# Gated network: combining weights multiplied in by GpSimd from a spread copy

### What is the reference?

```python
score = sigmoid(xn @ gate_w.T)                    # 16 experts
w = score where it is among the top 4, else 0
w = w / sum(w)
h_e = silu(xn @ e_win[e]) * (xn @ e_vin[e])       # every expert e
y = sum_e w[:, e] * (h_e @ e_wout[e]) + (silu(xn @ ws_in) * (xn @ vs_in)) @ ws_out
x = x + tanh(g_ffn[0]) * y
```

### What does the change do?

The selector matmul, its banks and the split of the weights into three bf16 parts go. The weights are transposed in f32, copied to SBUF (experts x 512 tokens), written by DMA to a DRAM scratch, and read back by DMA with a partition broadcast, as 128 x 8 x 512 f32 for a group. GpSimd multiplies each routed chunk's product by its part of that tile. Transposes, logits and routing run two groups ahead, and the first two groups are prepared before the first product. The gate and up results have three banks each.

```diff
-        w.select = k.weight(w.stage, p + "select", [3 * E, routed, P], BF16)
+        w.spread = k.scratch(p + "spread", [2, E, TILE])
...
-    G, U, C, Y, MISC = (0, 1), (2, 3), (4, 5), 6, 7
-    LINKS = {0: 12, 2: 26}
+    G, U, Y, MISC = (0, 1, 2), (3, 4, 5), 6, 7
+    LINKS = {0: 7, 2: 21}
     MARK = -2.0
     PAD = -1.0
+    STEPS = (0, 1, 5)
...
+        per = w.E // w.routed
+        rows = P // per
+
+        def body(g, has_prev, has_next):
+            N, through = f.G0 + g.n, w.spread[g.u]
+            done = f.spread_in(g) - 16 * (1 + per)
+            sp.wait_ge(s["combT"], N + 1)
+            wait(sp, s["spread"], done)
+            sp.dma_start(through, f.combT[g.u]).then_inc(s["spread"], 16)
+            sp.wait_ge(s["spread"], done + 16)
+            wait(sp, s["h"], f.W0 + (g.n - 1) * w.routed)
+            for e in range(per):
+                source = through.rearrange("(c e) t -> e c t", e=per)[e]
+                sp.dma_start(f.spread[g.u][e * rows:(e + 1) * rows], source.partition_broadcast(rows)).then_inc(s["spread"], 16)
+
+        k.over_groups(w.stage, body)
+
+    def spread_in(f, g):
+
+        return f.S0 + 16 * (1 + f.w.E // f.w.routed) * (g.n + 1)
...
+    def ring3(f, g, c):
+
+        return (g.n * f.w.chunks + c) % 3
...
-                out = misc.bitcast(BF16)
                 pe.wait_ge(s["comb"], N + 1)
                 for t in range(T):
-                    last = pe.transpose(out[0:f.wide, t * P:(t + 1) * P], f.comb3[g.u][:, t, :], k.ident_b[:])
+                    last = pe.transpose(misc[0:w.E, t * P:(t + 1) * P], f.comb[g.u][:, t, :], k.ident[:])
                 last.then_inc(s["combT_mm"], 1)
...
         def up(g, c):
-            m, i = f.C0 + g.n * CH + c, f.par(g, c)
+            m, i = f.C0 + g.n * CH + c, f.ring3(g, c)
             if c == 0:
                 pe.wait_ge(s["low"], f.G0 + g.n + 1)
-            wait(pe, s["silu"], m - 1)
+            wait(pe, s["silu"], m - 2)
             product(k.bank(f.G[i]), f.gate_h[:, c, :], f.gate_l[:, c, :], g).then_inc(s["gate"], 1)
-            wait(pe, s["h"], m - 1)
+            wait(pe, s["prod"], m - 2)
             product(k.bank(f.U[i]), f.up_h[:, c, :], f.up_l[:, c, :], g).then_inc(s["up"], 1)
-            if c < R:
-                if c == 0:
-                    pe.wait_ge(s["combT"], f.G0 + g.n + 1)
-                pe.matmul(k.bank(f.C[i]), w.select[:, c, :], f.combT[g.u], start=True, stop=True).then_inc(s["weight"], 1)
 
         def down(g, c):
             m = f.C0 + g.n * CH + c
             if c == 0:
                 wait(pe, s["added"], f.G0 + g.n)
-            pe.wait_ge(s["h"], m + 1)
+            if c < R:
+                pe.wait_ge(s["h"], f.W0 + g.n * R + c + 1)
+            else:
+                pe.wait_ge(s["prod"], m + 1)
...
-                if c in (1, 3, 6) and has_next:
-                    prepare(g.next(), (1, 3, 6).index(c))
+                if c in f.STEPS and k.two_ahead(g):
+                    prepare(g.next().next(), f.STEPS.index(c))
...
-        for step in range(3):
-            prepare(k.first(w.stage), step)
+        for g in (k.first(w.stage), k.first(w.stage).next()):
+            for step in range(3):
+                prepare(g, step)
...
-                act.activation(f.combT[g.u], misc.bitcast(BF16)[0:3 * w.E, 0:TILE], ACT.Copy).then_inc(s["combT"], 1)
+                if g.n > 1:
+                    act.wait_ge(s["spread"], f.spread_in(g.prev().prev()))
+                act.activation(f.combT[g.u], misc[0:w.E, :], ACT.Copy).then_inc(s["combT"], 1)
 
         def silu(g, c):
-            m, i = f.C0 + g.n * CH + c, f.par(g, c)
+            m = f.C0 + g.n * CH + c
             act.wait_ge(s["gate"], m + 1)
-            wait(act, s["h"], m - 1)
-            act.activation(f.gated[i], k.bank(f.G[i]), ACT.Silu).then_inc(s["silu"], 1)
+            wait(act, s["prod"], m - 1)
+            act.activation(f.gated[f.par(g, c)], k.bank(f.G[f.ring3(g, c)]), ACT.Silu).then_inc(s["silu"], 1)
...
+        def weigh(g, c):
+            m = f.C0 + g.n * CH + c
+            if c == 0:
+                pool.wait_ge(s["spread"], f.spread_in(g))
+            pool.wait_ge(s["prod"], m + 1)
+            wait(pool, s["down"], m - f.ring + 1)
+            pool.tensor_tensor(f.h[c % f.ring], f.prod[c % 2], f.spread[g.u][:, c, :], ALU.mult).then_inc(s["h"], 1)
+
+        def body(g, has_prev, has_next):
+            for c in range(R):
+                weigh(g, c)
+                if c == CH - 3 and g.n + 3 < g.count:
+                    k.ln_rstd(pool, Group(g.n + 3, g.count, g.base), L0 + g.n + 3)
...
-        def split(link, g):
-
-            u = g.u
-            c3 = [f.comb3[u][:, :, j * E:(j + 1) * E] for j in range(3)]
-            link(dve.tensor_copy(c3[0], f.comb[u]))
-            link(dve.tensor_tensor(f.part[u], f.comb[u], c3[0], ALU.subtract))
-            link(dve.tensor_copy(c3[1], f.part[u]))
-            link(dve.tensor_tensor(f.part[u], f.part[u], c3[1], ALU.subtract))
-            dve.tensor_copy(c3[2], f.part[u]).then_inc(s["comb"], 1)
...
-                dve.tensor_tensor(f.prod[i], f.gated[i], k.bank(f.U[i]), ALU.mult).then_inc(s["prod"], 1)
-                dve.wait_ge(s["prod"], f.W0 + g.n * R + c + 1)
-                dve.wait_ge(s["weight"], f.W0 + g.n * R + c + 1)
-                wait(dve, s["down"], m - f.ring + 1)
-                dve.tensor_tensor(f.h[c % f.ring], f.prod[i], k.bank(f.C[i]), ALU.mult).then_inc(s["h"], 1)
+                wait(dve, s["h"], f.W0 + g.n * R + c - 1)
+                out = f.prod[c % 2]
             else:
                 wait(dve, s["down"], m - f.ring + 1)
-                dve.tensor_tensor(f.h[c % f.ring], f.gated[i], k.bank(f.U[i]), ALU.mult).then_inc(s["h"], 1)
+                out = f.h[c % f.ring]
+            dve.tensor_tensor(out, f.gated[i], k.bank(f.U[f.ring3(g, c)]), ALU.mult).then_inc(s["prod"], 1)
...
-                if c == 0 and has_next:
-                    k.ln_stats(dve, g.next(), L0 + g.next().n)
                 hidden(g, c)
-                if c == 0 and has_next:
-                    k.ln_apply(dve, g.next(), L0 + g.next().n, f.xn)
+                if g.n + 3 < g.count:
+                    later = Group(g.n + 3, g.count, g.base)
+                    if c == CH - 3:
+                        k.ln_stats(dve, later, L0 + later.n)
+                    elif c == CH - 1:
+                        k.ln_apply(dve, later, L0 + later.n, f.xn)
                 if c == 1 and has_prev:
                     residual(g.prev())
-                if has_next:
-                    if c == 2:
-                        parts(g.next())
-                    if w.layer == 0 and c == 4:
-                        route_top(g.next())
-                    if w.layer == 2 and c == 3:
-                        route_distance(g.next())
-                    if w.layer == 2 and c == 4:
-                        route_zone(g.next())
+                if c == 2 and has_next:
+                    parts(g.next())
+                if c == 3 and k.two_ahead(g):
+                    route_top(g.next().next())
...
+        first, second = k.first(w.stage), k.first(w.stage).next()
+        k.ln_stats(dve, second, L0 + 1)
+        k.ln_apply(dve, second, L0 + 1, f.xn)
+        if w.layer == 0:
+            route_top(first)
+        else:
+            route_distance(first)
+            route_zone(first)
         weight_parts()
-        parts(k.first(w.stage))
+        parts(first)
         if w.layer == 0:
-            route_top(k.first(w.stage))
```

More of the change, by code:

```diff
@@ L152, in weight, with scratch @@
         return t
+    def scratch(k, name, shape):
+        return k.nc.dram_tensor(name, shape, F32).ap()
     def row(k, stage, name, parts):
@@ L1131, in __init__ @@
         f.max8, f.top = k.two(T, 8), k.two(T, 8)
-        f.cw, f.comb, f.part = k.two(T, E), k.two(T, E), k.two(T, E)
+        f.cw, f.comb = k.two(T, E), k.two(T, E)
         f.sum, f.inv = k.two(T), k.two(T)
-        f.wide = 3 * E if 3 * E <= 32 else 72
-        f.comb3 = k.two(T, f.wide, dt=BF16)
-        f.combT = k.two(TILE, parts=3 * E, dt=BF16)
+        f.combT, f.spread = k.two(TILE, parts=E), k.two(w.routed, TILE)
         f.inh, f.dist, f.zone, f.zw, f.fb = (k.two(T, E) for _ in range(5))
@@ L1144, in __init__ @@
         if before is None:
-            f.s = k.sems("f02_", "high_w xnT high low logits score exps route dist comb combT_mm combT gate up weight silu prod h down added")
-            f.G0 = f.C0 = f.W0 = f.R0 = 0
+            f.s = k.sems("f02_", "high_w xnT high low logits score exps route dist comb combT_mm combT spread gate up silu prod h down added")
+            f.G0 = f.C0 = f.W0 = f.R0 = f.S0 = 0
         else:
@@ L1150, in __init__ @@
             f.G0, f.C0, f.W0, f.R0 = n, n * b.chunks, n * b.routed, n * f.LINKS[b.layer]
+            f.S0 = before.spread_in(k.last(b.stage))
     def sync(f, sp):
-        k, w = f.k, f.w
+        k, w, s = f.k, f.w, f.s
         k.begin(sp, w.stage)
```

(50 more changed lines are left out.)

### What did one profiled run look like?

The page is one execution under the profiler, slowest core; times in us unless marked ns, Lnnn a source line. Parts: engine busy times, 40 slices in busy tenths (PEclk is TensorE's granted clock), DMA queues, the critical chain, the costliest instruction groups (busy, mean ns, idle before and its releaser), DMA issues.

```text
span 2236.2 us, 48345 instructions; the slowest of 8 cores (2214.8 to 2236.2 us)
## 1 busy us (share of the span) xinstructions
PE 1980.3 (89%) x19652; PEld 1459.0 (65%) x19652; DVE 1549.4 (69%) x3905; ACT 1056.8 (47%) x1598; POOL 442.9 (20%) x506
## 2 busy tenths in 40 slices
PE   5999999699999997999999999999973768678699
PEld 3666666577777775777777777777742335455498
DVE  3777776577767766877777777777738768657544
ACT  2555555333333333666666666666641534324321
POOL 2122121000000002222223222223212016213100
PEclk9999999699999998999999999999985876585599
DMA  6000000000000000000000000000000000000100
GB/s 192 9 8 11 8 8 6 23 1 1 1 1 1 1 1 9 6 6 4 4 5 4 4 4 7 4 4 1 2 1 38 0 17 1 19 12 1 38 1 10
DMA packets 15399, 26.71 MB, mean 12 GB/s; under 512 B 4677, under 2 KB 10676, under 8 KB 14668
## 3 DMA queue, kind: packets, MB, share of 16 engines
q1 hardware_dynamic: 14084, 23.27, 3.4%
q10 hardware_dynamic: 1096, 0.37, 0.1%
HBM read 23.10 MB, written 0.52 MB: 11 GB/s over the span
## 4 chain that ended last, share of the span: by engine, by line
PE 47%; DVE 20%; ACT 7%; issue 4%; POOL 1%; DMA 0%; DVEq 0%; SPq 0%; POOLq 0%; ACTq 0%
PE psum L1211 8%; PE psum L1188 3%; PE psum L1189 3%; PE psum L1190 3%; PE psum L1622 3%; DVE sb_arena L1893 3%; PE psum L2338 3%; PE psum L1203 2%; PE psum L789 2%; PE psum L1556 2%; DVE sb_arena L1941 2%; PE psum L1604 2%; PE psum L1558 2%; PE psum L1557 2%; PE psum L2057 2%
## 5 line engine op out<-in xcount | busy, mean ns | idle before, releaser
L1824 POOL TENSOR_TENSOR sb_arena<-sb_arena 128x1024 f32<-128x1024 f32 x64 | 122.5, 1915 | 485.9 <-DVE sb_arena L1900 485.9
L1262 ACT ACTIVATE sb_arena<-psum 128x512 f32<-128x512 f32 x160 | 95.5, 598 | 226.0 <-PE psum L1190 224.2
L229 POOL TENSOR_TENSOR sb_ln_ve<-sb_ln_mom,sb_eps 128x4 f32<-128x4 f32 x72 | 14.4, 200 | 888.3 <-DVE sb_ln_mom L223 888.3
L1893 DVE TENSOR_REDUCE sb_arena<-sb_arena 77x16 f32<-77x1024 f32 (+1 forms) x128 | 154.7, 1208 | 50.6 <-ACT sb_arena L1700 30.9
L1556 PE MATMUL psum<-sb_rounded 128*77 128x512 f32 (+1 forms) x384 | 181.8, 473 | 5.6 <-DVE sb_rounded L1886 3.9
L1211 PE MATMUL psum<-sb_f_down,sb_arena 128*128 128x128 f32 x1280 | 183.5, 287 | 0.0
L1211 PEld LDWEIGHTS psum<-sb_f_down,sb_arena 128*128 128x128 f32 x1280 | 156.6, 192 | 33.3 <-issue 31.9
L1388 DVE TENSOR_TENSOR sb_arena<-sb_arena,psum 128x512 f32<-128x512 f32 x144 | 98.8, 686 | 114.8 <-PE psum L1190 68.1
L527 ACT ACTIVATE sb_arena<-psum 77x1024 f32<-77x1024 f32 x128 | 130.8, 1022 | 92.2 <-PE psum L414 92.2
L1557 PE MATMUL psum<-sb_rounded 128*77 128x512 f32 (+1 forms) x384 | 152.0, 396 | 0.0
L1558 PE MATMUL psum<-sb_rounded 128*77 128x512 f32 (+1 forms) x384 | 151.9, 396 | 0.0
(11 more groups left out here) (293 smaller groups left out, 4615.3 us busy)
## 6 DMA issues: line engine op xcount, KB each, us to landing
sb_arena<-in_ctx_T_dram SPq DMA_DIRECT2D x20, 154.0 KB, 2.4
sb_arena<-in_ctx_tok_dram SPq DMA_DIRECT2D x16, 154.0 KB
sb_x<-in_x_dram SPq DMA_DIRECT2D x2, 1216.0 KB, 19.3
sb_x_wide<-in_f_w_dram SPq DMA_DIRECT2D x1, 2048.0 KB, 8.2
sb_arena<-in_f_w_dram SPq DMA_DIRECT2D x4, 512.0 KB, 6.9
sb_x<-in_x_dram SPq DMA_DIRECT2D x1, 1152.0 KB, 14.5
sb_f_down<-in_f_down_dram SPq DMA_DIRECT2D x1, 576.0 KB
sb_arena<-in_f_gate_dram SPq DMA_DIRECT2D x1, 576.0 KB, 3.5
```

The source lines that it names most:

```text
L1824: pool.tensor_tensor(q, q, f.inv[1].unsqueeze(2).broadcast_to([P, HEADS, f.hd]), ALU.mult).then_inc(s["qn"], 1)
L1893: dve.tensor_reduce(f.ss[j][0:n], f.sq[j][0:n].rearrange("p (h d) -> p h d", h=HEADS), AX, ALU.add).then_inc(s["ss" + e], 1)
```

### What were the times without the change?

| what | value |
|---|---|
| median of 3 runs | 2236.25 us (2235.45 to 2238.3) |
| the profiled execution | 2237.98 us, span 2236.2 us |
| TensorE busy over the span | 1980.3 us (89%) |
| VectorE, ScalarE, GpSimd | 69%, 47%, 20% |
| down matmul L1211, share of the chain that ended last | 8% |
| weight matmul L1203, the same | 2% |
| weight matmul L1203 | 144 of them, median 387 ns |
| products L1188, L1189, L1190 | 320 each, mean 439, 399, 399 ns |
| VectorE products L1388, L1392 | 144 each, mean 686, 687 ns |

### What did the forecast say?

TensorE was taken to bound the first gated stage. From 2236 us, 78 us come off (67, about 8 and 3), 18 us of prologues and 6 us of stalls go on: 2182 us, range 2158 to 2214 us.

### Faster or slower?

Faster: a run takes 2.7% less time than it did.

The changed kernel takes 2173.89 us (median of 4 runs, 2172.88 to 2175.11) against 2235.85 us before: ratio 0.9725, 95% interval 0.9709 to 0.974, 62 us less. Some executions of any of these kernels are slower because the cores of one die have a lower granted clock; ratios, and the times given with them, leave these out. The profiled execution has a span of 2171.0 us on its slowest core, and cores from 2157.3 to 2171.0 us.

A forecast was written before the change was run, and what follows sets the result against it.

The forecast's parts named there:

- The main cause: First gated stage, 16 groups: TensorE is the bound, busy 126.00 of 126.00 us; removing the matmul saves 0.52 us per routed chunk.
- The rate taken from the shared chunk: Gated stages: a routed chunk takes 2.80 us, the shared one without weight matmul 2.28 us, so 0.52 us saved each.
- What stands beside TensorE: Gated loop: added work lies mostly beside TensorE; VectorE loses a 0.69 us product per chunk, three banks should cover 2.5 us routing.
- GpSimd at 1 us for 512 columns: Gated loop: GpSimd's multiply needs about 1 us, half of its 1915 ns for 1024 columns, against a 2.28 us chunk.
- The spread: Gated loop: each group's 2 MB read was put at under 12 us, against a group of about 22 us.
- A spread of 30 us per group: First stage, strongest way to end slower: 16 groups at the DMA's pace, near 2310 us; slower in any way 0.09.
- The prologue of layer 0: First gated stage: preparing both groups before the first product, and the DRAM round trip, add an estimated 8 us.
- the 6 us allowed for stalls: Allowance of 6 us for small stalls where TensorE waits on ScalarE or on the weighted tile.
- The short stage of layer 2: Second gated stage, two groups: 16 chunks give back about 8 us, routing 3 us more; the prologue costs 10 us.
- the routing inside the loop: Short second stage: routing no longer standing in the loop was guessed to give back 3 us.

### Why was the prediction right, and where its steps were off?

Predicted were 2182 us (2158 to 2214), measured 2173.9: the direction and the size hold, and the range holds the time. That the sum came within 8 us is in part luck, as several of its terms were off in both directions.

- **The main cause: TensorE bounds the gated stage, and the change takes a matmul off it in every routed chunk.** This held. Routed chunks went from 2.80 to 2.28 us, the time that the shared chunk, which has no such matmul, already took before, and a group from 26.2 to 22.3 us. Putting an equal matmul (48 rows, bf16) back into the changed kernel made groups 26.4 us and the time about 2244 us, 70 us more, against the 75 us reckoned as 144 x 0.52. Leaving the matmul out of the old kernel, with nothing else changed, brought its groups to 23.1 us and the time to about 2189 us.
- **Why one matmul costs 0.52 us was not asked.** A full-height matmul of the same 512 columns costs 0.23 us (2205.6 us with it put into the changed kernel as fp32r), and with 128 rows in bf16 the time is 2206.15 us. So 32 us of the 70 are the columns, and 38 us are the height of 48 (in layer 2: 24) rows between matmuls of 128. The rate taken from the shared chunk carried both, so the sum did not suffer. The weight load of 48 rows began 0.33 us after the start of the matmul ahead, and the full-height load behind it 0.32 us later, where full-height matmuls follow each other after 0.23 to 0.24 us. The Trainium skill, TensorE: Matmul & The Clock Gate, section Part 3, The mechanism, says in one sentence that a weight load overlaps matmuls in flight only when their row groups differ, and in another that a load into the background weight buffer is pulled ahead of them too. The traces contradict the first for full-height loads (one began at 608.40 us, beside a full-height matmul that had begun at 608.39) and fit the second; which buffer a load went to, no trace here shows. The same page's section on LDWEIGHTS has a load take equally long whatever its rows, and there the trace agrees: 93 ns for 48 rows, 96 ns for 128.
- **What stands beside TensorE was said to be covered.** In the steady loop it was: TensorE busy 135.00 us of 135.00. But the other parts were not only cost. With the selector left out of the old kernel, groups took 23.1 us, not the 22.1 that the rate promised, because TensorE then waited for the weights and for VectorE's second product. The other parts of the change give 0.8 us of that, 13 us over 16 groups, which the prediction had put down to the matmul. Neither three banks (22.3 us a group with two) nor GpSimd (22.3 us with VectorE doing the product) is needed for it alone.
- **GpSimd at 1 us for 512 columns was mis-sized.** It takes 1.297 us. At half of each group it still had room.
- **The spread, the read of the weights back from DRAM, was put at under 12 us, which was mis-sized, and harmless in the loop.** A load of 2048 KB had landed in 8.2 us; here the first spread took 12.3 us on core 1 (issued at 446.57, GpSimd starts at 458.86) and 15.0 us on core 4. A group of 22.3 us covers it. A spread of 30 us per group, the way to end slower that was named, did not come about.
- **The prologue of layer 0, put at 8 us, was about right, and the 6 us allowed for stalls were partly used there:** the first product comes 6.4 us later after the stage's start, and in the first group TensorE waits once more for the spread. From the timeline of the kernel after, core 4 (SPq is the queue that issues the DMAs, L1170 to DRAM, L1175 back), and below it from its windows:

```profile
436.55 0.33 SPq L1170 DMA_DIRECT2D f_spread<-sb_arena  x1
...
438.14 1.34 SPq L1175 DMA_DIRECT2D sb_arena<-f_spread  x2
...
451.28 0.40 PE L1217 MATMUL psum<-sb_rounded 128*128 128x512 f32 x1
...
453.14 3.92 POOL L1316 TENSOR_TENSOR sb_arena<-sb_arena 128x512 f32<-128x512 f32 x3 [7.50 <-DMA sb_arena<-f_spread]
...
454.45 1.91 PE L1237 MATMUL psum<-sb_f_down,sb_arena 128*128 128x128 f32 x8 [2.77 <-POOL sb_arena L1316]
```

```profile
451.68:454.45 2.77, 0.00 (x0) 0.00 (x0) 0.00 (x0) 1.08 (x2) 1.31 (x2) 1.00 0.08 18
456.00:458.00 2.00, 2.00 (x7) 1.61 (x7) 1.60 (x1) 0.32 (x1) 1.05 (x1) 0.50 0.00 0
```

The last product matmul of the third chunk starts at 451.28, the weights are there at 453.14, and the first down matmul starts at 454.45 after 2.77 us of idle TensorE; over the cores this wait was 0.2 to 1.1 us on 0 to 3 and 2.5 to 3.1 us on 4 to 7. On core 4 the granted clock was 1.00 during the wait and 0.50 from 456 to 458 us, and the third and fourth chunk took 5.99 and 3.22 us, against 3.04 and 2.28 us on core 1, which had waited 0.51 us. These 3.9 us are most of what the stage of layer 0 takes longer on core 4 than on core 1 (381.6 against 377.3 us).
- **The short stage of layer 2 was mis-sized as a whole.** Forecast were 11 us back, 8 for the matmuls and 3 for the routing, and 10 us more prologue. The prologue grew by 11.5 us (17.5 to 29.0 us to the first product, two routings one behind the other), but the stage became 3 to 4 us shorter on cores 0 to 3, so the loop gave back 15 to 16 us. The term that was too small is the routing inside the loop. In the kernel before, core 1, TensorE waited 3.30 us for it, the granted clock was 0.50 for the 5 us behind the wait, and the two chunks around it took 6.87 and 5.12 us where others take 2.80: 6.4 us in place of 3. On cores 4 to 7 the stage got no shorter. The windows of the kernel after, core 1, and then core 4, over the same stretch of layer 2:

```profile
1920.00:1930.00 10.00, 10.00 (x62) 8.79 (x61) 3.44 (x5) 2.46 (x5) 5.99 (x5) 1.00 0.01 2
```

```profile
1920.00:1930.00 10.00, 10.00 (x54) 8.93 (x53) 3.08 (x5) 2.39 (x4) 5.12 (x4) 0.81 0.01 2
```

Both are full of matmuls, at a granted clock of 1.00 and of 0.81, and a chunk takes 2.28 and 2.64 us. The slower die sets the time of the kernel, but it had this clock in only some profiles: in the kernel with the product given back to VectorE, all cores took 67.5 to 68.4 us for this stage.

### What carries over to other kernels?

Price an instruction from its neighbourhood, by the distance between starts with it and without it, not by its own duration: this matmul (a selector of 48 rows between matmuls of 128) showed 387 ns, as its neighbours nearly do, and cost 0.51 us. On TensorE, look at the height of a stray matmul between full ones before moving its work to a DMA, a DRAM scratch and another engine: padding the selector's operands to 128 rows is estimated, from 0.51 to 0.24 us in 144 chunks, to give at most 39 us with no other change, where the whole change gave 62 (not run on the kernel before). And when a busy engine is relieved, waits that it hid come up: 1.0 us a group of 22.1 here, of which the rest of the change happened to remove 0.8.

### What did the runs show of the hardware?

- A matmul of 48 or 24 rows between matmuls of 128 rows costs 0.51 us (bf16), one of 128 rows 0.24 us in bf16 and 0.23 us in fp32r, with 512 columns at granted clock 1.00.
- GpSimd and VectorE get into each other's way, but not in every operation. Groups of VectorE's instructions from 500 to 700 us (tiles, count, busy us, mean ns, idle before), first the kernel with VectorE weighing, then the kernel after:

```profile
L1433 DVE TENSOR_TENSOR sb_arena<-sb_arena 128x512 f32<-128x512 f32 x72 | 49.8, 692 | 3.0
...
L1415 DVE TENSOR_TENSOR sb_rounded<-sb_arena,sb_rounded 128x512 fp32r<-128x512 f32 x9 | 6.2, 692 | 0.3
...
L1343 DVE COPY sb_arena<-sb_arena 128x16 f32<-128x16 f32 x9 | 1.6, 175 | 0.3
```

```profile
L1416 DVE TENSOR_TENSOR sb_rounded<-sb_arena,sb_rounded 128x512 fp32r<-128x512 f32 x9 | 14.9, 1651 | 0.3
...
L1344 DVE COPY sb_arena<-sb_arena 128x16 f32<-128x16 f32 x9 | 9.2, 1024 | 0.3
```

The subtraction of two SBUF tiles (L1415, L1416 after) takes 692 ns beside an idle GpSimd and 1651 ns beside a multiplying one; a copy of 16 columns (L1343, L1344 after) takes 175 and 1024 ns; the product with one operand in PSUM keeps its 685 ns, and the cast of 512 columns its 420 ns. From the timeline of the kernel after, core 6:

```profile
618.35 1.27 POOL L1316 TENSOR_TENSOR sb_arena<-sb_arena 128x512 f32<-128x512 f32 x1 [1.23 <-DVE sb_arena L1428]
...
618.64 1.02 DVE L1344 COPY sb_arena<-sb_arena 128x16 f32<-128x16 f32 x1
```

The copy ends at 619.66, 0.04 us after GpSimd's multiply. It looks as if it had stood still until then, which no experiment here proves. The Trainium skill, GPSIMD Engine Reference, section 1. Specifications, has the two share their SBUF interfaces, with contention where VectorE reads two SBUF inputs or runs in a two-port mode; the trace agrees for the two inputs, and the copy is slowed as well. VectorE had the time to spare, so this cost nothing here.
- Eight cores reading 2 MB each from 32 KB of DRAM had it, at the first spread, 12.1 to 15.0 us after its issue. That one kept TensorE waiting for 0.2 to 3.1 us; the 15 that followed, one for each group, did not slow it.
- TensorE's granted clock was 0.50 in stretches shortly behind waits of 2.77 us (456 to 458 us, kernel after, core 4) and 3.30 us (1965 to 1970 us, kernel before, core 1), and 1.00 behind a wait of 0.51 us (460.2 to 464 us, kernel after, core 1).
